# Conditioning matmuls of an adaptive FFN: batches 2 to 30 turned from "W stationary, 128 columns of x" to "x stationary, 512 columns of W"

## The chip, the cores and the metric

One NeuronCore of a Trainium2 chip runs the whole kernel. The metric is the device time of one execution, in microseconds (us). A batch here is one of 32 sequences of 128 tokens.

## What is computed

The reference, cut to what matters:

```python
B, S, D, I = 32, 128, 512, 1536
c = einsum('bsd,bdh->bsh', x, W[cat_ids]) + b[cat_ids][:, None, :]   # W: 64 x 512 x 512, f32
h = act_qdq(c)                       # 16-bit fake quantisation by the max over the whole tensor
up = act_qdq(h @ lpbq_dequant(w_up).T)
gate = act_qdq(h @ lpbq_dequant(w_gate).T)
sig = fixed_qdq_u16(sigmoid(gate))
gate = act_qdq(gate * sig)
o = act_qdq(gate * up)
return x + o @ lpbq_dequant(w_down).T
```

`act_qdq` needs the maximum over all tokens before it can quantise one of them. So each stage ends at a maximum, and the next stage starts behind it. The change touches only the first line, `c`, in float32.

## The kernel before, in words

The program is written by hand, engine by engine, with semaphores. All buffers have fixed places in SBUF. Stages follow each other: conditioning (`c`, 32 batches), gate projection, up projection, maxima of the product, down projection. In the last three TensorE multiplies float16 parts.

Conditioning works through the 32 batches in order, four to a chunk (`BPC` = 4, batch b = 4i + r). Its data path for one batch before the change:

- SP loads x of the batch into `x_ring` (L389, 256 KB) and the 512x512 W of its category into `w_ring` (L409, 1 MB). Both rings have four slots. The load of W into a slot waits for `cond_done` of the batch four before.
- TensorE (PE) turns x: `turn_x` (L801), four 128x128 float32 transposes into bank 4 or 5. ACT copies the result to SBUF: `copy_xt` (L579), into one of two `xt` slots; it waits for the transposes and for the matmuls of the batch two before, which read that slot.
- PE multiplies: `cond_matmul` (L815). For each of four output blocks m and four contraction blocks k, a 128x128 block of W is stationary and the 128 columns of `xt` move. The output has the hidden dimension on partitions and the sequence along the bank; that is the layout that the next stage needs. Bank r takes batch r of a chunk.
- DVE adds the bias out of the bank into `cond_head` (`add_bias`, L1121), and after each chunk takes the maximum (L1137).

PE's order is `turn_x` of the next batch, then `cond_matmul` of this one. Batches 0 and 1 have a form of their own (`cond_halves`, L838), because their W arrives in pieces, and the last batch finishes in two halves (its first half into bank 0, its second into bank 3), so that DVE can start on the first half (L1187, L1172).

The gate weights are prepared beside it. DVE takes block maxima of them during chunks 1 to 3 (L1150). Behind the last of these come the steps and reciprocals (L1071 to L1073), a maximum over the partitions on POOL (L562), and, in chunk 4 behind the bias of batch 16, the scale (`weight_scale`, L1079 to L1087), which raises `wscale_ready`. Each slot r of chunks 4 to 6 then has DVE quantise one slice (L1099, L1101) and ACT make its high part (`high_part`, L587) behind its `copy_xt`; DVE's `low_part` (L1107) follows a few slots later. Each engine works through its own queue strictly in the written order: in chunk 4, ACT's first `high_part` stands behind the `copy_xt` of batch 18 and ahead of that of batch 19. When all low parts are made, SP loads the up weights (L433), whose block maxima DVE takes early in the gate stage (L1292).

A float32 matmul or its weight load shows in the trace as two records, a float32 transpose as one, a float16 matmul as one.

Of the kernel before, what the change touches and what calls it, by code (L numbers as in the profile page):

```python
# [6 lines left out]
B, S, H = 32, 128, 512  # L7
# [4 lines left out]
P = 128  # L12
CHUNK = 512
CHUNKS = B * S // CHUNK
BPC = CHUNK // S
KH = H // P
# [23 lines left out]
HALVED = 2  # L40
# [15 lines left out]
def adaln_ffn(nc, x, cats, cond_w, cond_b, w_gate, w_up, w_down, out):  # L56
    f32, f16, i16 = mybir.dt.float32, mybir.dt.float16, mybir.dt.int16
    i32, u16, bf16 = mybir.dt.int32, mybir.dt.uint16, mybir.dt.bfloat16
    ALU, ACT, AX = mybir.AluOpType, mybir.ActivationFunctionType, mybir.AxisListType
# [7 lines left out]
    with ctx:  # L67
# [15 lines left out]
        bias_rows = place("bias_rows", 80 * K, [H], f32)  # L83
        onehot = place("onehot", 82 * K, [B], f32)
        xcode = place("xcode", 84 * K, [KH * CHUNK], i16)
        wd_tile = place("wd_tile", 88 * K, [INNER], f32)
        wq = place("wq", 80 * K, [512], i16)
        ramp = place("ramp", 94 * K, [32], f32)
# [48 lines left out]
        ident32 = place("ident32", C + 4608, [P], f32)  # L137
# [121 lines left out]
        def half_bank(r, m):  # L259

            return ((psum[0], psum[2], psum[3], wt_bank32), (psum[1], bias_bank, psum[0], wt_bank32))[r][m]

        def down_bank(h, r):

            if h == 0:
                return psum[r][:, :]
            if r < 2:
                return psum[BPC + r][:, :]
            if r == 2:
                return wt_bank[:, :, :, :].rearrange("p h k n -> p (h k n)").bitcast(f32)  # L270
            return bias_bank[:, :]
# [10 lines left out]
        def sem(name):  # L282
            return ctx.enter_context(nc.semaphore(name))
# [4 lines left out]
        w_in = [sem(f"w_in{n}") for n in range(BPC)]  # L288
# [6 lines left out]

        x_turned, x_copied = sem("x_turned"), sem("x_copied")
        cond_done, cond_copied = sem("cond_done"), sem("cond_copied")
        last_half_done, last_half_copied = sem("last_half_done"), sem("last_half_copied")

        w_rounded, w_stepped = sem("w_rounded"), sem("w_stepped")  # L300
# [268 lines left out]
        def _(act):  # L569
# [33 lines left out]
            def turn_wt(w, it, j):  # L603
                n = WSLICES * w + SLICES * it + j
                act.wait_ge(w_low, n + 1)
                for h in range(2):
# [3 lines left out]
                        dst = wt_down[:, h, 4 * j:4 * j + 4, bass.ds(it * P, P)]  # L610
                    act.dma_start(dst, wparts[:, j, h, :], transpose=True).then_inc(wt_ready[j], 16)

            def cond_chunk(i, first, weights=None):
                for r in range(BPC):
                    copy_xt(i, r, first)
                    if weights == 2 and r == 2:
                        act.wait_ge(wscale_ready, 1)
                    if weights is not None and r >= weights:
                        high_part(0, BPC * (i - 4) + r - 2, BPC * (i - 4) + r - 2, 0)

            cond_chunk(0, True)
            with act.Fori(1, 4) as i:
                cond_chunk(i, False)
            cond_chunk(4, False, 2)
            for i in range(5, CHUNKS - 1):
                cond_chunk(i, False, 0)
            for r in range(BPC):
                copy_xt(CHUNKS - 1, r, False)
                if r < 2:
                    high_part(0, WSLICES - 2 + r, WSLICES - 2 + r, 0)  # L630

# [152 lines left out]
        def _(pe):  # L784
# [9 lines left out]
            def turn_x(i, r, first):  # L794
                b = BPC * i + r
                pe.wait_ge(x_in[r], 16 * i + 16)
                if not first or r >= 2:
                    pe.wait_ge(x_copied, b - 1)
                by_part = x_ring[:, r, :].rearrange("s (p k) -> s k p", k=KH)
                for k in range(KH):  # L800
                    mm = nc.tensor.transpose(psum[4 + r % 2][:, k * S:(k + 1) * S], by_part[:, k, :], ident32[:, :])  # L801
                mm.then_inc(x_turned, 1)

            def cond_matmul(i, r, first, last=False, between=None):
                b = BPC * i + r
                pe.wait_ge(x_copied, b + 1)
                pe.wait_ge(w_in[r], 16 * i + 16)
                if not first:
                    pe.wait_ge(cond_copied, b - BPC + 1)
                if last:  # L810
                    pe.wait_ge(cond_copied, B - BPC + 1)
                for m in range(KH):
                    bank = psum[0] if last and m < KH // 2 else psum[r]
                    for k in range(KH):
                        mm = nc.tensor.matmul(bank[:, m * S:(m + 1) * S], w_ring[:, r, k, m * P:(m + 1) * P],  # L815
                                              xt[:, r % 2, k, :], start=(k == 0), stop=(k == KH - 1))
                    if last and m == KH // 2 - 1:
                        mm.then_inc(last_half_done, 1)
                    if between and m == KH // 2 - 1:
                        between()  # L820
                mm.then_inc(cond_done, 1)

            def cond_halves(r, between):
# [42 lines left out]
            def first_cond_chunk():  # L866
                cond_halves(0, sum_bias_and_turn)
                cond_halves(1, lambda: turn_x(0, 2, True))
                pe.wait_ge(cond_copied, 1)
                cond_matmul(0, 2, True, False, lambda: turn_x(0, 3, True))  # L870
                cond_matmul(0, 3, True, False, lambda: turn_x(1, 0, False))

            def cond_chunk(i, first, last):
                for r in range(BPC):
                    if r < BPC - 1:
                        turn_x(i, r + 1, first)
                    elif not last:
                        turn_x(i + 1, 0, False)
                    cond_matmul(i, r, first, last and r == BPC - 1)

            turn_x(0, 0, True)
            spare_matmuls(5)
            first_cond_chunk()
            pe.wait_ge(cond_copied, HALVED)
            with pe.Fori(1, CHUNKS - 1) as i:
                cond_chunk(i, False, False)
            cond_chunk(CHUNKS - 1, False, True)

            def tile_matmul(i, c, n, wt, first):

# [144 lines left out]
        def _(dve):  # L1035
# [73 lines left out]

            def add_bias(i, r):  # L1110
                b = BPC * i + r
                dve.wait_ge(cond_done, b + 1)
                if isinstance(i, int) and b < HALVED:
                    for m in (0, 3, 1, 2):
# [66 lines left out]
            for half in range(2):  # L1181
                ks = slice(half * KH // 2, (half + 1) * KH // 2)
                if half == 0:
                    dve.wait_ge(last_half_done, 1)
                else:
                    dve.wait_ge(cond_done, B)
                V.tensor_tensor(cond_last[:, 0, ks, old:CHUNK],  # L1187
                                psum[half * (BPC - 1)][:, ks.start * S:ks.stop * S].rearrange("p (k s) -> p k s", s=S),
                                bias[:, B - 1, ks].unsqueeze(2).to_broadcast([P, KH // 2, S]),
                                ALU.add).then_inc(cond_copied if half else last_half_copied, 1)  # L1190
# [370 lines left out]
```

## Time and profile before

| | |
|---|---|
| median of 3 runs | 953.36 us (953.29 to 953.40) |
| the profiled execution | 953.2 us |
| its span, first to last instruction | 951.4 us |
| PE busy | 891.1 us, 94% |
| DVE busy | 643.4 us, 68% |
| ACT busy | 415.4 us, 44% |
| mean granted clock of TensorE | 0.971 of full speed |

Times in the rows are us from the span's start. A row of the timeline gives the start, the time to the end of the last of xN merged instructions, the engine, the line, the operation, out<-in, and in square brackets the idle time before it with what ended it. "Mean" or median durations of single instructions are in ns. PE matmuls overlap, so a group of n at pace p with single duration d lasts (n-1)p + d. PEld is the weight load, SPq and ACTq are the engines' DMA issues.

### The profile page before, as it was taken

How to read it: one execution, taken by the hardware profiler on the slowest of the kernel's cores; microseconds unless marked ns; L12 is line 12 of the kernel's file. 1: busy time of each engine (PE TensorE's matmuls, PEld its weight loads, DVE VectorE, ACT ScalarE, POOL GpSimd, SP SyncE). 2: the span in 40 equal slices, each digit the busy share in tenths (PEclk: the TensorE clock that was granted, in tenths of full speed). 3: DMA queues.
4: the chain of work that ended last, by engine and by line, in shares of the span. 5: the costliest groups of instructions: out<-in, count | busy, mean ns of one | idle time of the engine just before them, and what ended most of it. 6: DMA issues, size and time to landing. Idle time of an engine off the chain costs nothing.

```text
span 951.4 us, 12951 instructions
## 1 busy us (share of the span) xinstructions
PE 891.1 (94%) x4733; PEld 478.2 (50%) x4733; DVE 643.4 (68%) x760; ACT 415.4 (44%) x449; POOL 3.1 (0%) x12
## 2 busy tenths in 40 slices
PE   9999999999999999999999999980079999999998
PEld 7999994444444444444444444430034444444445
DVE  2448769654576444289898889669999877765511
ACT  1112233333223232399797872229875444454000
POOL 0000000000000000000000000000000000000000
PEclk9999999999999999999999999995589999999999
DMA  8999974744574334599999735999968899987231
GB/s 309 410 403 345 323 243 120 209 161 142 174 247 133 128 125 123 202 347 422 422 377 381 255 130 210 408 421 414 417 274 302 314 346 339 345 299 284 89 111 45
DMA packets 87573, 255.66 MB, mean 269 GB/s; under 512 B 37682, under 2 KB 37938, under 8 KB 83698
## 3 DMA queue, kind: packets, MB, share of 16 engines
q1 hardware_dynamic: 46898, 198.73, 55.8%
q10 hardware_dynamic: 40640, 56.51, 17.4%
q8 instruction: 17, 0.28, 0.1%
q14 instruction: 18, 0.15, 0.0%
HBM read 173.94 MB, written 73.66 MB: 260 GB/s over the span
## 4 chain that ended last, share of the span: by engine, by line
PE 91%; issue 6%; DMA 1%; ACT 1%; DVE 0%; ACTq 0%; SPq 0%; POOLq 0%; POOL 0%; DVEq 0%
PE bank L903 16%; PE bank L907 16%; PE bank L904 16%; PE bank L815 11%; PE bank L942 6%; PE bank L940 6%; PE bank L941 6%; PE bank L801 2%; PE bank L950 1%; PE wt_bank L942 1%; PE wt_bank L940 1%; PE wt_bank L941 1%; PE bias_bank L942 1%; PE bias_bank L940 1%; PE bias_bank L941 1%
## 5 line engine op out<-in xcount | busy, mean ns | idle before, releaser
L651 ACT ACTIVATE stage<-bank 128x512 f32<-128x512 f32 x186 | 108.2, 593 | 217.5 <-PE bank L907 161.9
L1225 DVE TENSOR_REDUCE tile_max<-stage 128x1 f32<-128x1536 f32 (+1 forms) x62 | 108.4, 1748 | 33.5 <-ACT stage L651 30.6
L903 PE MATMUL bank<-xq_head,wt_up 128*128 x336 | 127.4, 379 | 0.2 <-ACT stage L651 0.2
L903 PE MATMUL bank<-xq_head,wt_gate 128*128 (+1 forms) x336 | 127.4, 379 | 0.0
L907 PE MATMUL bank<-xq_head,wt_gate 128*128 (+1 forms) x336 | 127.4, 379 | 0.0
L904 PE MATMUL bank<-xq_head,wt_up 128*128 x336 | 127.3, 379 | 0.0
L907 PE MATMUL bank<-xq_head,wt_up 128*128 x336 | 127.3, 379 | 0.0
L904 PE MATMUL bank<-xq_head,wt_gate 128*128 (+1 forms) x336 | 127.3, 379 | 0.0
L815 PE MATMUL bank<-xt,w_ring 128*128 128x128 f32 x960 | 112.2, 275 | 0.0
L815 PEld LDWEIGHTS bank<-xt,w_ring 128*128 128x128 f32 x960 | 109.9, 192 | 0.1
L1107 DVE SCALAR_TENSOR_TENSOR wparts<-wf,scal,wparts 128x512 f16<-128x512 f32 (+1 forms) x31 | 23.1, 749 | 72.3 <-ACT wparts L587 72.3
L940 PE MATMUL bank<-wt_down,o_even 128*128 128x512 f16 x168 | 63.7, 379 | 0.0
L941 PE MATMUL bank<-wt_down,o_even 128*128 128x512 f16 x168 | 63.7, 379 | 0.0
L942 PE MATMUL bank<-wt_down,o_even 128*128 128x512 f16 x168 | 63.7, 379 | 0.0
L579 ACT ACTIVATE xt<-bank 128x512 f32<-128x512 f32 x32 | 19.1, 596 | 97.4 <-PE bank L801 97.4
L1494 DVE SCALAR_TENSOR_TENSOR y_out<-bank,scal,x_res 128x512 f32<-128x512 f32 x24 | 17.9, 747 | 64.0 <-PE bank L942 61.5
L1017 PE MATMUL bank<-wt_down 128*128 128x512 f16 x12 | 4.5, 556 | 54.3 <-DVE o_max L1419 54.3
L1419 DVE CUSTOM_DVE_ANT_0 junk<-act_codes,umag 128x1536 bf16<-128x1536 int16 x32 | 53.9, 1752 | 1.3 <-ACT umag L745 1.3
L693 ACT ACTIVATE code<-gate_ring,scal 128x1536 int16<-128x1536 f32 x32 | 50.3, 1571 | 10.3 <-DMA gate_ring<-gate_scratch 5.4
L1474 DVE SCALAR_TENSOR_TENSOR ocode<-act_codes,scal,ocode 128x1536 int16<-128x1536 int16 x30 | 54.3, 1811 | 0.3
L907 PEld LDWEIGHTS bank<-xq_head,wt_gate 128*128 128x128 f16 x336 | 32.9, 98 | 40.5 <-DVE xq_head L1212 1.3
L903 PEld LDWEIGHTS bank<-xq_head,wt_up 128*128 128x128 f16 x336 | 32.9, 98 | 40.3 <-ACT stage L651 0.7
(235 smaller groups left out, 1370.9 us busy)
## 6 DMA issues: line engine op xcount, KB each, us to landing
up_ring<-up_scratch SPq DMA_DIRECT2D x54, 768.0 KB, 7.2
w_ring<-in_L_cond_W_dram SPq DMA_DIRECT2D x30, 1024.0 KB, 7.5
gate_scratch<-stage ACTq DMA_DIRECT2D x32, 768.0 KB, 3.3
gate_ring<-gate_scratch SPq DMA_DIRECT2D x32, 768.0 KB, 8.0
up_scratch<-stage ACTq DMA_DIRECT2D x30, 768.0 KB, 6.6
product_scratch<-prod_ring SPq DMA_DIRECT2D x19, 768.0 KB, 6.5
back_ring<-product_scratch SPq DMA_DIRECT2D x19, 768.0 KB, 13.0
gate_even<-gate_scratch SPq DMA_DIRECT2D x16, 768.0 KB, 8.1
```

What stands on the lines that cost most here:

```text
L651: nc.scalar.activation(stage[:, q % 2, n % PIECE_TILES, :], up_bank(i, n), ACT.Copy)\
L693: nc.scalar.activation(code[:, j % 2, :], gate_ring[:, j % RING, :], ACT.Copy, scale=k_g)\
L815: mm = nc.tensor.matmul(bank[:, m * S:(m + 1) * S], w_ring[:, r, k, m * P:(m + 1) * P], xt[:, r % 2, k, :], start=(k == 0), stop=(k == KH ...
L903: nc.tensor.matmul(bank, w_hi, x_hi, start=(k == 0), stop=False)
L904: nc.tensor.matmul(bank, w_lo, x_hi, start=False, stop=False)
L907: mm = nc.tensor.matmul(bank, w_hi, x_lo, start=False, stop=(k == KH - 1))
L940: nc.tensor.matmul(bank, o_hi, wt_down[:, 0, k, :], start=(k == 0), stop=False)
L941: nc.tensor.matmul(bank, o_hi, wt_down[:, 1, k, :], start=False, stop=False)
L942: return nc.tensor.matmul(bank, o_lo, wt_down[:, 0, k, :], start=False, stop=(k == NT - 1))
L1225: V.tensor_reduce(tile_max[:, side, bass.ds(Q * i + q, 1)], stage[:, q % 2, :, :].rearrange("p t c -> p (t c)"), AX.X, ALU.max, apply_abso ...
L1419: V.tensor_tensor_reduce(junk[:, k % 2, :], act_piece(max_piece(k)), umag[:, k % MSLOTS, :], 1.0, 0.0, ALU.mult, ALU.max, o_max[:, k:k + 1 ...
L1474: V.scalar_tensor_tensor(out=ocode[:, q % 2, :], in0=act_piece(n), scalar=k_o, in1=ocode[:, q % 2, :], op0=ALU.mult, op1=ALU.mult).then_in ...
```

## The change

For batches 2 to 30 the roles in the matmul are exchanged. `cond_matmul` makes x stationary (four blocks k) and moves 512 columns of W, so four matmuls of 512 columns take the place of sixteen of 128. The product then has the sequence on partitions, so two steps are added: ACT copies it to SBUF (`copy_y`, new line L624, two `y_cond` slots), and PE turns it with four 128x128 transposes (`turn_y`, L850) into bank 2 or 3. DVE's bias add now reads that bank and waits for `y_turned`. The products alternate between banks 0 and 1 (batch 2 uses bank 3). Batches 0, 1 and 31 keep the old form.

```diff
+        y_cond = place("y_cond", 84 * K, [2, H], f32)
...
+        def cond_bank(b_first, r):
+
+            return psum[3] if b_first and r == HALVED else psum[r % 2]
...
+            def copy_y(i, r, first):
+                b = BPC * i + r
+                act.wait_ge(cond_done, b + 1)
+                if not first:
+                    act.wait_ge(y_turned, b - HALVED - 1)
+                nc.scalar.activation(y_cond[:, r % 2, :], cond_bank(first, r)[:, :], ACT.Copy).then_inc(y_copied, 1)
+
+            def copy_y_before(i, r):
+
+                copy_y(i if r else i - 1, (r - 1) % BPC, False)
...
                 for r in range(BPC):
                     copy_xt(i, r, first)
+                    if first and r > HALVED:
+                        copy_y(0, r - 1, True)
+                    elif not first and isinstance(i, int) and i == 1 and r == 0:
+                        copy_y(0, BPC - 1, True)
+                    elif not first:
+                        copy_y_before(i, r)
...
-            def cond_matmul(i, r, first, last=False, between=None):
+            def cond_matmul(i, r, first, between=None):
                 b = BPC * i + r
+                bank = cond_bank(first, r)
                 pe.wait_ge(x_copied, b + 1)
                 pe.wait_ge(w_in[r], 16 * i + 16)
-                if not first:
-                    pe.wait_ge(cond_copied, b - BPC + 1)
...
+                if first:
+                    pe.wait_ge(cond_copied, b - 1)
+                else:
+                    pe.wait_ge(y_copied, b - HALVED - 1)
+                for k in range(KH):
+                    mm = nc.tensor.matmul(bank[:, :], xt[:, r % 2, k, :], w_ring[:, r, k, :],
+                                          start=(k == 0), stop=(k == KH - 1))
+                    if between and k == 0:
+                        between()
+                mm.then_inc(cond_done, 1)
+
+            def turn_y(i, r):
+                b = BPC * i + r
+                pe.wait_ge(y_copied, b - HALVED + 1)
+                pe.wait_ge(cond_copied, b - 1)
                 for m in range(KH):
...
+                    mm = nc.tensor.transpose(psum[2 + r % 2][:, m * S:(m + 1) * S],
+                                             y_cond[:, r % 2, m * P:(m + 1) * P], ident32[:, :])
+                mm.then_inc(y_turned, 1)
...
-            def cond_chunk(i, first, last):
+            def cond_chunk(i, last):
                 for r in range(BPC):
                     if r < BPC - 1:
-                        turn_x(i, r + 1, first)
+                        turn_x(i, r + 1, False)
                     elif not last:
                         turn_x(i + 1, 0, False)
-                    cond_matmul(i, r, first, last and r == BPC - 1)
+                    if last and r == BPC - 1:
+                        turn_y(i, r - 1)
+                        last_cond_matmul()
+                        continue
+                    cond_matmul(i, r, False)
+                    turn_y(i if r else i - 1, (r - 1) % BPC)
...
             def add_bias(i, r):
...
+                dve.wait_ge(y_turned, b - HALVED + 1)
                 V.tensor_tensor(cond_chunk_at(i)[:, :, :, r * S:(r + 1) * S].rearrange("p a k s -> p (a k) s"),
-                                psum[r][:, :].rearrange("p (k s) -> p k s", k=KH),
+                                psum[2 + r % 2][:, :].rearrange("p (k s) -> p k s", k=KH),
```

`last_cond_matmul` holds the old sixteen matmuls for batch 31, in banks 1 and 3 in place of 0 and 3.

Rows of the order in which instructions stand on an engine follow. On PE, one batch inside the loop over chunks 1 to 6, before the change (`xt` is x turned, `ident_98` the identity):

```order
L815 MATMUL bank<-xt,w_ring 128x128 [waits cond_copied]
L815 MATMUL bank<-xt,w_ring 128x128 x15
L801 MATMUL bank<-ident_98,x_ring 128x128 [waits x_copied,x_in2]
L801 MATMUL bank<-ident_98,x_ring 128x128 x3
L806 REGISTER_ALU
L809 REGISTER_ALU [waits w_in1,x_copied]
```

and in the changed program:

```order
L839 MATMUL bank<-w_ring,xt 128x512 [waits y_copied]
L839 MATMUL bank<-w_ring,xt 128x512 x3
L847 ISA
L850 MATMUL bank<-ident_99,y_cond 128x128 [waits cond_copied,y_copied]
L850 MATMUL bank<-ident_99,y_cond 128x128 x3
L826 MATMUL bank<-ident_99,x_ring 128x128 [waits x_copied,x_in2]
L826 MATMUL bank<-ident_99,x_ring 128x128 x3
```

Sixteen matmuls became four wide ones, and four transposes of the batch before stand behind them, ahead of those of the next x.

On PE at the end of the stage, in the changed program (batch 30, then 31; `wparts` belongs to the next stage):

```order
L839 MATMUL bank<-w_ring,xt 128x512 [waits y_copied,w_in2,x_copied]
L839 MATMUL bank<-w_ring,xt 128x512 x3
L850 MATMUL bank<-ident_99,y_cond 128x128 [waits cond_copied,y_copied]
L850 MATMUL bank<-ident_99,y_cond 128x128 x3
L850 MATMUL bank<-ident_99,y_cond 128x128 [waits cond_copied,y_copied]
L850 MATMUL bank<-ident_99,y_cond 128x128 x3
L863 MATMUL bank<-xt,w_ring 128x128 [waits w_in3,x_copied]
```

Before, batch 31 followed batch 30 with nothing between; now the products of batches 29 and 30 are both turned there.

On ACT in chunk 4, in the changed program, from the copy of x of batch 18 on:

```order
L585 ACTIVATE xt<-bank 128x512 [waits cond_done,x_turned]
L624 ACTIVATE y_cond<-bank 128x512 [waits y_turned,cond_done]
L593 ACTIVATE wparts<-wf,scal 128x512 [waits w_stepped,wscale_ready]
L585 ACTIVATE xt<-bank 128x512 [waits cond_done,x_turned]
L624 ACTIVATE y_cond<-bank 128x512 [waits y_turned,cond_done]
L593 ACTIVATE wparts<-wf,scal 128x512 [waits w_stepped]
```

The `y_cond` rows are new; the first `wparts` row still stands ahead of the copy of x of batch 19 and waits for `wscale_ready`.

## Rows read from the trace of the kernel before

**Rows 1.** The page: busy times, the clock granted in 40 slices, the chain.

```profile
PE 891.1 (94%) x4733; PEld 478.2 (50%) x4733; DVE 643.4 (68%) x760; ACT 415.4 (44%) x449; POOL 3.1 (0%) x12
...
PEclk9999999999999999999999999995589999999999
...
PE 91%; issue 6%; DMA 1%; ACT 1%; DVE 0%; ACTq 0%; SPq 0%; POOLq 0%; POOL 0%; DVEq 0%
```

**Rows 2.** Waits of PE over the whole span: who, for whom, total, times, longest.

```profile
PE bank L1017 <- DVE o_max L1419: 54.3, 1, 54.3
...
PE bank L838 <- DMA w_ring<-in_L_cond_W_dram: 0.6, 1, 0.6
```

**Rows 3.** Windows: PE, PEld, DVE, ACT, POOL busy, clock, DMA share, GB/s.

```profile
17.00:25.00 8.00, 8.00 (x72) 7.95 (x71) 1.82 (x5) 1.19 (x2) 0.00 (x0) 1.00 1.02 415
...
45.00:65.00 20.00, 20.00 (x180) 20.00 (x179) 8.52 (x8) 2.98 (x5) 0.00 (x0) 1.00 1.03 410
...
85.00:105.00 20.00, 20.00 (x180) 20.00 (x180) 17.21 (x25) 6.81 (x12) 0.00 (x0) 1.00 0.93 325
```

**Rows 4.** Timeline of PE, 73 to 87 us.

```profile
73.90 0.64 PE L801 MATMUL bank<-ident,x_ring 128*128 128x128 f32 x4
74.38 3.74 PE L815 MATMUL bank<-xt,w_ring 128*128 128x128 f32 x32
...
86.06 0.64 PE L801 MATMUL bank<-ident,x_ring 128*128 128x128 f32 x4
86.54 0.72 PE L815 MATMUL bank<-xt,w_ring 128*128 128x128 f32 x5
```

**Rows 5.** Single durations by line: ns min/median/max, first and last start.

```profile
L815 PEld LDWEIGHTS bank<-xt,w_ring x960: 186/192/202, 17.1 to 138.0; 128*128 128x128 f32 x192
L815 PE MATMUL bank<-xt,w_ring x960: 275/275/348, 17.1 to 138.2; 128*128 128x128 f32 x192
...
L801 PEld LDWEIGHTS bank<-ident,x_ring x128: 195/211/220, 4.9 to 130.9; 128*128 128x128 f32 x128
...
L861 PE MATMUL bias_bank<-onehot,bias_rows x8: 272/272/293, 9.4 to 10.2; 64*128 64x32 f32 x8
...
L855 PE MATMUL bank<-ident,wparts x32: 219/219/219, 139.2 to 140.9; 128*128 128x128 f16 x32
```

**Rows 6.** Timeline of PE at 9 us, 139 us and 145 us.

```profile
9.43 1.07 PE L861 MATMUL bias_bank<-onehot,bias_rows 64*128 64x32 f32 x8
...
139.16 1.95 PE L855 MATMUL bank<-ident,wparts 128*128 128x128 f16 x32
...
145.05 0.38 PE L903 MATMUL bank<-xq_head,wt_gate 128*128 128x512 f16 x1
...
149.37 0.38 PE L907 MATMUL bank<-xq_head,wt_gate 128*128 128x512 f16 x1
```

**Rows 7.** Timelines of DVE and ACT, 73 to 87 us.

```profile
74.10 0.69 DVE L1121 TENSOR_TENSOR cond_head<-bank,bias 128x512 f32<-128x512 f32 x1 [3.36 <-PE bank L815]
...
83.67 0.15 DVE L1087 COPY scal<-scal 128x1 f32<-128x1 f32 x1
...
83.86 0.72 ACT L587 ACTIVATE wparts<-wf,scal 128x512 f16<-128x512 f32 x1 [4.63 <-DVE scal L1087]
84.48 0.58 ACT L579 ACTIVATE xt<-bank 128x512 f32<-128x512 f32 x1
```

**Rows 8.** Timeline of DVE, ACT and PE at the stage's end, 126 to 142 us.

```profile
131.12 7.31 PE L815 MATMUL bank<-xt,w_ring 128*128 128x128 f32 x64
131.32 0.60 ACT L579 ACTIVATE xt<-bank 128x512 f32<-128x512 f32 x1 [3.46 <-PE bank L801]
...
134.90 0.69 DVE L1121 TENSOR_TENSOR cond_last<-bank,bias 128x512 f32<-128x512 f32 x1 [2.70 <-PE bank L815]
...
138.54 0.42 DVE L1187 TENSOR_TENSOR cond_last<-bank,bias 128x256 f32<-128x256 f32 x1 [0.25 <-PE bank L815]
```

**Rows 9.** The load of the up weights: its issue, time to landing, and first reader.

```profile
132.22 0.40 SPq L433 DMA_DIRECT2D wf<-in_L_ffn_w_up_dram x1
...
DMA to landing us min/median/max: 12.2/12.2/12.2
...
147.53 6.55 DVE L1292 TENSOR_REDUCE wstep<-wf 128x192 f32<-128x6144 f32 x1
```

**Rows 10.** PE's first matmul behind a wait for DVE, timeline at 141 us.

```profile
141.33 0.43 DVE L1212 TENSOR_TENSOR xq_head<-xcode,xq_head 128x512 f16<-128x512 int16 x1
...
141.87 0.38 PE L907 MATMUL bank<-xq_head,wt_gate 128*128 128x512 f16 x1
```

More of the change, by code:

```diff
@@ L297, in adaln_ffn @@
         cond_done, cond_copied = sem("cond_done"), sem("cond_copied")
+        y_copied, y_turned = sem("y_copied"), sem("y_turned")
         last_half_done, last_half_copied = sem("last_half_done"), sem("last_half_copied")
@@ L621, in _ @@
             cond_chunk(0, True)
-            with act.Fori(1, 4) as i:
+            cond_chunk(1, False)
+            with act.Fori(2, 4) as i:
                 cond_chunk(i, False)
@@ L628, in _ @@
                 copy_xt(CHUNKS - 1, r, False)
+                copy_y_before(CHUNKS - 1, r)
                 if r < 2:
@@ L802, in turn_x @@
                 mm.then_inc(x_turned, 1)
-            def cond_matmul(i, r, first, last=False, between=None):
+            def cond_matmul(i, r, first, between=None):
                 b = BPC * i + r
+                bank = cond_bank(first, r)
                 pe.wait_ge(x_copied, b + 1)
                 pe.wait_ge(w_in[r], 16 * i + 16)
-                if not first:
-                    pe.wait_ge(cond_copied, b - BPC + 1)
-                if last:
-                    pe.wait_ge(cond_copied, B - BPC + 1)
-                for m in range(KH):
-                    bank = psum[0] if last and m < KH // 2 else psum[r]
+                if first:
[8 more added lines that the diff above has]
+                mm.then_inc(cond_done, 1)
@@ new lines, in turn_y, with last_cond_matmul @@
+            def turn_y(i, r):
+                b = BPC * i + r
+                pe.wait_ge(y_copied, b - HALVED + 1)
+                pe.wait_ge(cond_copied, b - 1)
+                for m in range(KH):
+                    mm = nc.tensor.transpose(psum[2 + r % 2][:, m * S:(m + 1) * S],
+                                             y_cond[:, r % 2, m * P:(m + 1) * P], ident32[:, :])
+                mm.then_inc(y_turned, 1)
+            def last_cond_matmul():
+                pe.wait_ge(x_copied, B)
+                pe.wait_ge(w_in[BPC - 1], 16 * CHUNKS)
+                for m in range(KH):
+                    if m == KH // 2:
+                        pe.wait_ge(cond_copied, B - HALVED)
+                    bank = psum[1] if m < KH // 2 else psum[BPC - 1]
@@ L814, in cond_matmul @@
                     for k in range(KH):
-                        mm = nc.tensor.matmul(bank[:, m * S:(m + 1) * S], w_ring[:, r, k, m * P:(m + 1) * P],
-                                              xt[:, r % 2, k, :], start=(k == 0), stop=(k == KH - 1))
-                    if last and m == KH // 2 - 1:
+                        mm = nc.tensor.matmul(bank[:, m * S:(m + 1) * S], w_ring[:, BPC - 1, k, m * P:(m + 1) * P],
+                                              xt[:, (BPC - 1) % 2, k, :], start=(k == 0), stop=(k == KH - 1))
@@ L818, in cond_matmul @@
+                    if m == KH // 2 - 1:
                         mm.then_inc(last_half_done, 1)
-                    if between and m == KH // 2 - 1:
-                        between()
                 mm.then_inc(cond_done, 1)
@@ L868, in first_cond_chunk @@
                 cond_halves(1, lambda: turn_x(0, 2, True))
-                pe.wait_ge(cond_copied, 1)
-                cond_matmul(0, 2, True, False, lambda: turn_x(0, 3, True))
-                cond_matmul(0, 3, True, False, lambda: turn_x(1, 0, False))
-            def cond_chunk(i, first, last):
+                cond_matmul(0, 2, True, lambda: turn_x(0, 3, True))
+                cond_matmul(0, 3, True, lambda: turn_x(1, 0, False))
+                turn_y(0, 2)
+            def cond_chunk(i, last):
                 for r in range(BPC):
                     if r < BPC - 1:
-                        turn_x(i, r + 1, first)
+                        turn_x(i, r + 1, False)
                     elif not last:
                         turn_x(i + 1, 0, False)
-                    cond_matmul(i, r, first, last and r == BPC - 1)
+                    if last and r == BPC - 1:
[4 more added lines that the diff above has]
+                    turn_y(i if r else i - 1, (r - 1) % BPC)
             turn_x(0, 0, True)
@@ L883, in _ @@
             first_cond_chunk()
-            pe.wait_ge(cond_copied, HALVED)
             with pe.Fori(1, CHUNKS - 1) as i:
-                cond_chunk(i, False, False)
-            cond_chunk(CHUNKS - 1, False, True)
+                cond_chunk(i, False)
+            cond_chunk(CHUNKS - 1, True)
             def tile_matmul(i, c, n, wt, first):
@@ L1111, in add_bias @@
                 b = BPC * i + r
-                dve.wait_ge(cond_done, b + 1)
                 if isinstance(i, int) and b < HALVED:
+                    dve.wait_ge(cond_done, b + 1)
                     for m in (0, 3, 1, 2):
@@ L1187, in _ @@
                 V.tensor_tensor(cond_last[:, 0, ks, old:CHUNK],
-                                psum[half * (BPC - 1)][:, ks.start * S:ks.stop * S].rearrange("p (k s) -> p k s", s=S),
+                                psum[BPC - 1 if half else 1][:, ks.start * S:ks.stop * S].rearrange("p (k s) -> p k s", s=S),
                                 bias[:, B - 1, ks].unsqueeze(2).to_broadcast([P, KH // 2, S]),
```

## The prediction

> **What bounds the kernel now.** I read the page first. PE is busy for 94% of the span and makes up 91% of the chain that ended last, and its clock is at full speed in all of the first 27 of 40 slices [rows 1]; the conditioning stage, up to 138 us, lies in the first six. Then the waits of PE: one long one, 54.3 us in the maxima stage, far from this change, and before 140 us hardly anything, 0.6 us for the first W [rows 2]. The windows show PE busy for 8.00 of 8 us and 20.00 of 20 us in this stage [rows 3]. So conditioning is bound by TensorE, and so is the gate stage behind it. What PE gets longer or shorter here moves the end one for one, and other engines count only where they make PE wait.
>
> The PE timeline gives the beat. Transposes of x start at 73.90 and, three batches later, at 86.06: 4.053 us a batch, of which the four transposes take 0.476 (73.90 to 74.38 is 0.48) and the 32 records of the sixteen matmuls the rest, 3.577 us [rows 4], or 111.7 ns a record. That is also (3.74 - 0.275) / 31.
>
> **Term 1, the matmuls.** 29 batches (2 to 30) exchange 32 records of 128 moving columns for 8 records of 512. The product of columns and records is the same, 4096; the question is what a float32 column costs. The nearest rows are in float16: 128 columns go at (1.95 - 0.219) / 31 = 55.8 ns, 512 columns at (149.37 - 145.05) / 20 = 216 ns [rows 5, 6]. Between them lies 160 ns for 384 columns, so 0.417 ns a column and 2.4 ns a record. The float32 record of 128 columns takes 111.7, twice 55.8: it looks like two passes of its columns. Two passes of 512 are 2 x 216 = 432 ns, and a batch is 8 x 0.432 = 3.456 us, 0.12 less than now. That is the value I take, because it needs nothing but rows at this clock and explains 111.7 to the nanosecond. The bounds are 8 x 0.216 = 1.73 us (one pass; rival 1) and 8 x 4 x 0.1117 = 3.57 us (nothing saved).
>
> Something speaks for the lower bound. The bias sum has float32 records with only 32 moving columns, and they go at (1.07 - 0.272) / 7 = 114 ns, no faster than those of 128 [rows 5, 6]. So a float32 weight load has a floor of its own near 112 ns, and the narrow matmuls of today could stand on that floor rather than on their columns. The single duration argues the other way, 275 ns against 219 in float16, 56 more, the size of one more pass [rows 5]; but the one of 32 columns has 272 as well, so it is a weak witness. The Trainium skill ("TensorE: Matmul & The Clock Gate", on LDWEIGHTS) puts a weight load at its columns over 1.2 GHz, 107 ns for 128, which by itself would favour wide moving operands; the same skill ("FP8 and Floating Point Precision", on the PE's number formats) says that true float32 takes four passes through the array. By the first alone this term would be the one-pass value, by the second the two passes a record that I take; no run here separates them yet.
>
> **Term 2, the transposes of y.** 29 x 4 float32 transposes of 128x128 are added on PE. Those of x take 119 ns each (0.476 / 4). Their stationary operand is read with a stride of four elements, and its load takes 211 ns where that of a contiguous block takes 192 [rows 5]; blocks of `y_cond` are contiguous, so 112 ns, or 0.447 a batch, is the value, with 0.476 as its upper bound.
>
> Terms 1 and 2 together: -0.12 + 0.447 = +0.325 us a batch (new beat 4.38), times 29 = **+9.4 us**. With the upper bounds of both, 29 x 0.476 = 13.8; with the transposes at 112 ns and no cost besides the bare columns (8 x 0.427 = 3.41) it is 8.2.
>
> **What is hidden.** ACT's 29 new copies, 0.60 us each by the same form [rows 7], run while PE multiplies the next batch (3.46 us); ACT then has 1.2 us of work a batch, 1.9 with a high part, of 4.38. Without that cover each would cost up to 0.6. PE's turn of batch b-1 stands behind the matmuls of batch b, so its copy had 3.4 us. DVE keeps its instructions but gets each bias add a beat later. Its load in chunks 4 to 6 is 17.21 of 20 us [rows 3], 86%, and falls with the longer beat. The same 1.31 MB a batch (1.57 with a gate slice) now have 4.38 us in place of 4.05. Two banks for products and two for turned ones suffice at these lags.
>
> **Term 3, the later bias at the weight scale.** DVE runs without a pause from the bias of batch 15 (74.10) to the scale (83.67 + 0.15), then ACT makes the first high part (83.86) and only then copies x of batch 19, done at 85.06 [rows 7]. Now PE needs it at 86.54 [rows 4]; a copy that ends at 85.06 would let PE start some 0.15 later (in the gate stage DVE's end at 141.76 gives PE's start at 141.87 [rows 10], and a float32 load starts 0.1 ahead of its matmul), so 1.3 us are spare. With the change, the bias of batch 15 waits for `turn_y(15)`, which stands behind the matmuls of batch 16: one new beat, 4.38, plus 0.45 later, 4.83 in all. The chain behind it is unbroken, so the copy of batch 19 slips 4.83. PE's own need for it slips by three longer beats and one `turn_y`, 3 x 0.325 + 0.447 = 1.42. The stall is 4.83 - 1.42 - 1.33 = **+2.1 us**, once. After it DVE has caught up (a slot of chunk 4 costs it 2.8 us of 4.38), and high parts lag two slots behind their quantising, so it does not return.
>
> **Term 4, the stage's end.** Batch 31 now waits for `turn_y(30)`, which waits for ACT's copy of batch 30, behind which little else stands on PE. Copy: 0.04 after the matmuls end, 0.60 long, some 0.15 to PE: 0.80 after the end. PE would otherwise be there, with batch 29 turned, 0.29 after the end (its records start 0.59 - 0.43 = 0.16 ahead of that end, plus 0.447). **+0.5 us**. Behind it nothing changes: DVE has 3.64 us between the bias of batch 30 and the second half of batch 31 (134.90, 138.54), with 0.25 idle [rows 8], and still has 3.6. SP's load of the up weights, behind the last low part, is issued 3.0 us before the stage's end instead of 6.3. It landed at 132.2 + 12.2 = 144.4 for a reader at 147.5 [rows 9], and now comes about level with it; a few tenths on DVE, which then idles before PE needs anything.
>
> **Sum.** 9.4 + 2.1 + 0.5 = +12.0 us on the profiled execution's 953.2 (span 951.4 and 1.8 around it), 965.2; the median, 953.36, is 0.16 higher, so **965.4 us**. A measurement of this kernel can tell 0.2%, 1.9 us, from no change.
>
> **Rivals.**
>
> 1. *One pass a record* (the other side, faster). Today's matmuls stand on the weight-load floor, and a wide record takes 216 ns. PE's batch is then 0.476 + 1.73 + 0.447 = 2.65 us, and the transfers bind: 1.31 MB, 1.57 with a gate slice (12 batches), at 410 GB/s [rows 3] are 3.2 and 3.83 us. 12 x 3.83 + 17 x 3.2 against 29 x 4.053 saves 17 us; the stall of term 3 grows to some 4, since the chain on DVE doesn't shorten; with the end, about 941.5. It decides as soon as a wide record is under 380 ns, where 8 records save what the transposes and terms 3 and 4 cost (0.447 + 2.6 / 29 = 0.54 a batch). For it: the 114 ns at 32 columns. Against: the exact doubling of 55.8. Chance 8%.
> 2. *The lag hurts more than once*: turns or copies wait each batch, or each chunk's maximum (2.3 us on DVE) delays a high part and with it the next x. Against it are the orders: the lags are a full batch. Three more stalls like term 3 would give 972. Chance 5%.
> 3. *The clock falls* in the 2 us in which PE now stands still in chunk 4. Where PE stood for 54 us the clock went to half [rows 1, 2]; for gaps of 2 us there is no row. Some 3 us of work at half speed would add 3: 968. Chance 7%.
> 4. *Float32 wide records save nothing* against 111.7 x 4: 29 x 0.12 = 3.5 more, 969. Chance 8%. That everything cancels to within 0.2%: 1%.
>
> **How the numbers follow.** The forecast as worked out, with terms 2 and 3 a little up or down, has 71%, and the rest is as given. The range takes the lower ends of terms 1 to 3 (8.2 + 1.2 + 0.3, 963) and reaches up to rivals 3 and 4, 969.5; it leaves out rival 1, most of rival 2 and some margin. Faster by over 0.2% is rival 1 and its weaker forms, 8%; within 0.2%, 1%; slower 91%.
>
> **What would show it.** Records of `cond_matmul`: 8 a batch at about 432 ns (216: rival 1; 447: rival 4). Transposes of y at 112 ns. A beat of 4.38 us. One PE wait of about 2 us for `xt` in chunk 4, and one of 0.5 us for `y_cond` at the end; the clock still at full speed. Stages behind unchanged in length. A beat below 4.05 would refute the whole of it.

## The result, and the profile after

The changed kernel takes 966.83 us, median of four runs (965.42, 966.61, 967.04, 967.50), against 953.33 before: a ratio of 1.014, 95% interval 1.0122 to 1.0158. It is slower by 13.5 us. Four more runs, beside the first experiments, gave 965.02, 965.39, 965.60 and 967.83. The eight runs fall into two groups, 965.02 to 965.60 and 966.61 to 967.83, some 2 us apart; what sets them apart is the main finding below.

The profiled execution of the changed kernel took 967.5 us, its span 965.6. Its page:

```profile
PE 902.0 (93%) x4153; PEld 430.8 (45%) x4153; DVE 643.0 (67%) x760; ACT 431.3 (45%) x478; POOL 3.1 (0%) x12
...
PE 89%; issue 6%; DMA 2%; DVE 1%; ACT 1%; ACTq 0%; SPq 0%; POOLq 0%; POOL 0%; DVEq 0%
...
L839 PE MATMUL bank<-w_ring,xt 128*128 128x512 f32 x232 | 106.3, 601 | 1.9 <-ACT xt L585 1.9
```

Against [rows 1] PE lost 580 records but is busy 10.9 us longer: fewer records, more busy time (1.8 us of it from the lower clock below). There are 232 records of the wide matmul, 8 for each of 29 batches.

The timeline of PE, one beat (matmuls of a batch, turn of the product before, turn of the next x):

```profile
77.69 3.60 PE L839 MATMUL bank<-w_ring,xt 128*128 128x512 f32 x8
81.12 0.60 PE L850 MATMUL bank<-ident,y_cond 128*128 128x128 f32 x4
81.56 0.64 PE L826 MATMUL bank<-ident,x_ring 128*128 128x128 f32 x4
82.04 3.60 PE L839 MATMUL bank<-w_ring,xt 128*128 128x512 f32 x8
```

From 77.69 to 82.04 are 4.35 us (mean of 14 beats: 4.353; before 4.053, [rows 4]): 3.44 for the matmuls, 0.44 for the transposes of y, 0.48 for those of x. The durations of the single wide record, ns min/median/max:

```profile
L839 PE MATMUL bank<-w_ring,xt x232: 592/592/1061, 16.7 to 145.5; 128*128 128x512 f32 x116
```

So the pace of wide records is (3.60 - 0.592) / 7 = 429.7 ns.

The waits of PE over the whole span:

```profile
PE bank L1067 <- DVE o_max L1470: 54.7, 1, 54.7
PE bank L839 <- ACT xt L585: 1.9, 1, 1.9
PE bank L1000 <- DVE o_even L1502: 1.4, 1, 1.4
PE bank L813 <- DVE spare L1097: 1.2, 1, 1.2
PE bank L953 <- ACT stage L676: 1.1, 1, 1.1
PE bank L850 <- ACT y_cond L624: 0.3, 1, 0.3
```

The second line is the forecast wait for `xt` in chunk 4, the last the one for `y_cond` at the end of the stage. The fifth is longer than before: it lies at 422 us in the up stage and was 0.2. Around the wait in chunk 4, the timeline of PE:

```profile
90.27 0.64 PE L826 MATMUL bank<-ident,x_ring 128*128 128x128 f32 x4
92.78 5.40 PE L839 MATMUL bank<-w_ring,xt 128*128 128x512 f32 x8 [1.87 <-ACT xt L585]
98.02 0.60 PE L850 MATMUL bank<-ident,y_cond 128*128 128x128 f32 x4
```

and the windows (PE, PEld, DVE, ACT, POOL busy, granted clock, DMA share, GB/s):

```profile
91.00:93.00 2.00, 0.22 (x1) 0.22 (x2) 1.90 (x6) 1.48 (x3) 0.00 (x0) 1.00 0.87 299
93.00:95.00 2.00, 2.00 (x4) 0.84 (x4) 1.71 (x3) 1.31 (x3) 0.00 (x0) 0.64 0.95 388
95.00:97.00 2.00, 2.00 (x3) 0.78 (x3) 0.00 (x0) 0.00 (x0) 0.00 (x0) 0.50 0.07 26
97.00:99.00 2.00, 2.00 (x12) 1.31 (x11) 0.34 (x1) 0.78 (x2) 0.00 (x0) 1.00 0.00 0
```

The matmuls of batch 19 would have started at 90.75 and started at 92.78, 2.03 us late. Then the same eight records took 5.40 us instead of 3.60: the clock was granted at 0.50, 1.2 GHz, from shortly after PE had started again, and was back at 1.00, 2.4 GHz, by 97. That is 1.8 us on top of the stall. In the profiled execution of the later four (965.39 us, the low group) the same wait of 1.87 us stands there, the clock stays at 1.00, and the batch takes 3.70. Its timeline of PE and a window:

```profile
93.01 3.70 PE L839 MATMUL bank<-w_ring,xt 128*128 128x512 f32 x8 [1.87 <-ACT xt L585]
```

```profile
93.00:95.00 2.00, 1.99 (x5) 1.03 (x6) 1.94 (x4) 1.54 (x3) 0.00 (x0) 1.00 0.94 391
```

The account of the profiled execution, from the two traces: 29 beats of 4.353 against 4.053 are 8.7 us; the stall 2.0; the lower clock 1.8; the end of the stage 0.47 (the turn of y of batch 30 starts at 146.76 instead of 145.90 + 0.44, and takes 0.05 longer); 0.36 less at the start, where batch 2 begins at 16.72 instead of 17.08. That is 12.6, and the first gate matmul moved by 12.7 (141.44 to 154.13). The up stage added 0.9 (its wait), the maxima stage 0.4 and what follows it 0.2. Together 14.2, the difference of the spans.

### The profile page after: what moved, and what is told of

Its sections match the earlier page's. It is cut to its first block, busy times and chain, and to the rows that moved or that the text cites. A ratio compares the mean times of both kernels' runs of the same rounds, so it can differ in the third digit from the quotient of the medians.

```text
span 965.6 us, 11877 instructions
## 1 busy us (share of the span) xinstructions
PE 902.0 (93%) x4153; PEld 430.8 (45%) x4153; DVE 643.0 (67%) x760; ACT 431.3 (45%) x478; POOL 3.1 (0%) x12
## 4 chain that ended last, share of the span: by engine, by line
PE 89%; issue 6%; DMA 2%; DVE 1%; ACT 1%; ACTq 0%; SPq 0%; POOLq 0%; POOL 0%; DVEq 0%
PE bank L953 16%; PE bank L957 16%; PE bank L954 16%; PE bank L839 10%; PE bank L992 6%; PE bank L991 6%; PE bank L990 6%; PE bank L826 1%; PE bank L850 1%; PE bank L1000 1%; PE wt_bank L992 1%; PE wt_bank L990 1%; PE wt_bank L991 1%; PE bias_bank L992 1%; PE bias_bank L990 1%
## 5 line engine op out<-in xcount | busy, mean ns | idle before, releaser
L839 PE MATMUL bank<-w_ring,xt 128*128 128x512 f32 x232 | 106.3, 601 | 1.9 <-ACT xt L585 1.9
L839 PEld LDWEIGHTS bank<-w_ring,xt 128*128 128x128 f32 x232 | 42.6, 194 | 44.3 <-issue 42.2
L1172 DVE TENSOR_TENSOR cond_head<-bank,bias 128x512 f32<-128x512 f32 x26 | 17.9, 689 | 57.5 <-PE bank L850 57.5
L1067 PE MATMUL bank<-wt_down 128*128 128x512 f16 x12 | 4.5, 550 | 54.7 <-DVE o_max L1470 54.7
L789 ACT ACTIVATE ocode<-up_ring,scal 128x1536 int16<-128x1536 f32 x31 | 48.4, 1562 | 14.0 <-DVE o_odd_head L1535 7.9
L1525 DVE SCALAR_TENSOR_TENSOR ocode<-act_codes,scal,ocode 128x1536 int16<-128x1536 int16 x30 | 54.3, 1810 | 0.4
L624 ACT ACTIVATE y_cond<-bank 128x512 f32<-128x512 f32 x29 | 17.3, 597 | 77.2 <-PE bank L839 77.2
```

What stands on the lines that cost most here:

```text
L839: mm = nc.tensor.matmul(bank[:, :], xt[:, r % 2, k, :], w_ring[:, r, k, :], start=(k == 0), stop=(k == KH - 1))
L1525: V.scalar_tensor_tensor(out=ocode[:, q % 2, :], in0=act_piece(n), scalar=k_o, in1=ocode[:, q % 2, :], op0=ALU.mult, op1=ALU.mult).then_in ...
```

## The experiments

Each was run with its own runs of the kernel before on the same chip (medians 953.28, 953.31 and 953.19 in the three groups).

**e1: take the stall away.** In the changed kernel, ACT's first high part and its wait for the scale go one slot later:

```diff
-                    if weights == 2 and r == 2:
+                    if weights == 2 and r == 3:
                         act.wait_ge(wscale_ready, 1)
-                    if weights is not None and r >= weights:
+                        high_part(0, 0, 0, 0)
+                        high_part(0, 1, 1, 0)
+                    if weights == 0:
                         high_part(0, BPC * (i - 4) + r - 2, BPC * (i - 4) + r - 2, 0)
```

> The changed kernel, but ACT's first high part (and its wait for the weight scale) stands one slot later in chunk 4, behind the copies of x of batch 19 and of the product of batch 18. Theory: the 2.0 us stall goes, and with it the 1.8 us that batch 19 took longer at a granted clock of 0.5, since the clock fell only because PE stood still. So the beat stays 4.35 us through chunk 4, the clock stays 1.00 there, and the time falls by 3.8 us from a profiled execution's 967.5, to about 963.5. Rival: the clock falls there whatever PE does (2.0 us less, 965.5). Second rival: the wait for the scale only moves to batch 20 (copy of x of batch 20 late; no gain).

Measured: 963.46 us (963.02 to 963.62), ratio 1.0108 (1.0092 to 1.0123). No wait for `xt` is left among PE's waits, the clock is 1.00 throughout chunk 4, and the runs agree within 0.6 us. The timeline of PE at batch 19, and its window:

```profile
90.81 3.60 PE L841 MATMUL bank<-w_ring,xt 128*128 128x512 f32 x8
```

```profile
92.00:94.00 2.00, 2.00 (x6) 0.90 (x5) 1.97 (x4) 1.40 (x3) 0.00 (x0) 1.00 0.92 382
```

With the stall the lower clock is gone too. Which of the two brings the other, the next two runs test.

**e2 and e3: the stall alone, in the kernel before.** Five or eight idle copies on ACT ahead of the copy of x of batch 19:

```diff
...
+                    if weights == 2 and r == 3:
+                        for n in range(5):
+                            nc.scalar.activation(y_idle[:, :], spare[:, :], ACT.Copy).then_inc(idled, 1)
+                            act.wait_ge(idled, n + 1)
                     copy_xt(i, r, first)
...
```

> The kernel before, with five idle copies of 512 elements (about 0.65 us each with their waits) on ACT ahead of the copy of x of batch 19, so that PE stands still some 2 us there, as in the changed kernel; nothing else is changed. Theory: a stall of about 2 us alone brings the lower clock: 953.3 + 2 + 1 to 2 = 956.5, at least in some runs, which then spread by 1 to 2 us. Rival: the lower clock belongs to the wide matmuls or the transposes of the changed kernel: 955.3 in every run, clock 1.00.

> The same with eight idle copies: PE stands still about 4 us. Theory: the clock falls in every run: 953.3 + 4 + 1.8 or a little more = 959 to 960. Rival (the clock has to do with the changed instructions): 957.3.

Measured: e2 955.05 us (954.56 to 955.80 in 11 runs), 1.77 more than before, with a wait of 1.73. e3 959.27 us (958.29 to 959.37), 6.0 more, with a wait of 3.72. The timelines of PE behind the waits, e2:

```profile
88.50 3.84 PE L821 MATMUL bank<-xt,w_ring 128*128 128x128 f32 x32 [1.73 <-ACT xt L581]
```

and e3, with its windows:

```profile
90.38 5.47 PE L821 MATMUL bank<-xt,w_ring 128*128 128x128 f32 x32 [3.72 <-ACT xt L581]
```

```profile
90.00:92.00 2.00, 1.62 (x12) 1.62 (x13) 0.00 (x0) 2.00 (x4) 0.00 (x0) 0.89 0.63 236
92.00:94.00 2.00, 2.00 (x12) 2.00 (x11) 0.00 (x0) 0.03 (x1) 0.00 (x0) 0.50 0.04 14
```

My expectation for e2 (a lower clock at least in some runs) failed: the trace has the clock at 1.00, the highest of the 11 runs lies only 0.75 us above their median, and the standstill of 1.73 us cost just itself. In e3 the lower clock came, and the batch took 1.73 us longer. So a standstill of 3.72 us brings it without any wide matmul. Whether the wide matmuls or the turns of the product have a share in it behind a standstill of 1.87 us is not shown: no run with narrow matmuls stood for just as long. Over the profiled executions: PE stood for 0.89 us (e8), 1.60 us (e7) and 1.73 us (e2) with the clock at 1.00 after it, for 1.87 us twice, once with and once without the lower clock, for 3.72 us with it.

**e4: the changed kernel again,** beside these three.

> The changed kernel as it is, on the same chip as the three others. Theory: its runs spread by up to 2 us (965.4 to 967.5), because the clock falls or not behind the stall and for how long differs from run to run; the fastest is near 965.4, which is the sum worked out without a clock term. Rival: the spread comes from DMA landings later on, and the profile's stretch at the lower clock is the same in every run.

Measured: 965.50 us, runs 965.39, 967.83, 965.02, 965.60. The first is profiled and has the clock at 1.00. Between this trace and the one of 967.5 lie 2.0 us, of which the matmuls of batch 19 are 1.7 (5.40 against 3.70) and PE's wait in the maxima stage 0.4 (54.7 against 54.3). The mean granted clock of each run speaks for the same split: it is 0.970 in the four runs from 966.61 up, 0.972 in 965.02, 965.39 and 965.60, and 0.971 in 965.42; some 3.6 us at half clock in 965 are a difference of 0.002. Alone it does not prove it (one run of e7 has 0.970 where the others have 0.972, at the same time), and only one of the slower four has a trace. That each of them fell for the same reason stays inferred.

**e5: the wide matmuls alone,** in the kernel before. The product is neither copied nor turned back, so what goes on is laid out wrongly and the values are not the reference's:

```diff
+                if not last:
+                    for k in range(KH):
+                        mm = nc.tensor.matmul(psum[r][:, :], xt[:, r % 2, k, :], w_ring[:, r, k, :],
+                                              start=(k == 0), stop=(k == KH - 1))
...
```

> The kernel before with the wide matmuls alone in batches 2 to 30: 4 of 512 columns with x stationary in place of 16 of 128; no copy by ACT, no transposes of the product, so the product goes on with the sequence on partitions (values are not the reference's, this step is left out). Theory (two passes a record): 8 records of 429 ns take 3.435 us against 3.577: beat 3.91 us, 29 x 0.14 = 4.1 us faster, 949.2. If the narrow form had stood on a floor of the weight load far above its columns, the beat would be far lower; that is excluded by the changed kernel's own trace. Rival: without the transposes between them the wide matmuls uncover a wait for x or for W; then 951 to 953.

Measured: 948.73 us (948.50 to 949.97), ratio 0.9957 (0.9943 to 0.997): 4.6 us faster. Its beat:

```profile
83.64 3.60 PE L814 MATMUL bank<-w_ring,xt 128*128 128x512 f32 x8
87.07 0.63 PE L801 MATMUL bank<-ident,x_ring 128*128 128x128 f32 x4
87.54 3.60 PE L814 MATMUL bank<-w_ring,xt 128*128 128x512 f32 x8
```

From 83.64 to the next 87.54 are 3.90 us (mean of 25 beats: 3.906), 0.147 less than before; 29 of them are 4.3. This is all that the wide form gives here.

**e6: narrower still.** The kernel before, each matmul cut into two of 64 columns (64 records a batch):

```diff
+                        for c in range(2):
+                            for k in range(KH):
+                                at = m * S + c * S // 2
+                                mm = nc.tensor.matmul(psum[r][:, at:at + S // 2], w_ring[:, r, k, m * P:(m + 1) * P],
+                                                      xt[:, r % 2, k, c * S // 2:(c + 1) * S // 2],
...
```

> The kernel before with every matmul of batches 2 to 30 cut into two of 64 columns: 64 records a batch. If a float32 record is paid by its columns alone, it takes 2 x (26.7 + 2.4) = 58 ns, a batch 3.7 us, and the time is some 4 us above that of before, 957. If the weight load has a floor of 112 to 114 ns, as the bias sum's records of 32 columns say, a batch takes 64 x 0.113 = 7.2 us and the kernel 29 x 3.65 = 106 us more, 1059. My theory is the floor, that is, at 128 columns load and columns are tied.

Measured: 1055.80 us, ratio 1.108 (1.1063 to 1.1097). The timeline of PE:

```profile
63.02 7.26 PE L817 MATMUL bank<-xt,w_ring 128*128 128x64 f32 x64
70.12 0.68 PE L801 MATMUL bank<-ident,x_ring 128*128 128x128 f32 x4
```

7.10 us / 64 = 111 ns a record, the same as for 128 columns. Half the columns buy nothing: a float32 pair of load and matmul went no faster than some 111 ns, with 64 columns as with 128. The Trainium skill ("TensorE: Matmul & The Clock Gate", section "LDWEIGHTS (loading the stationary operand)") gives a load as its columns over 1.2, in ns; for 128 that is an estimate of 107 ns, and the 111 ns of this run are near it.

**e7: the added steps alone.** The changed kernel with sixteen narrow matmuls again in `cond_matmul`, its copies and turns of the product kept. What is turned is laid out wrongly then, and the values are not the reference's:

```diff
+                for m in range(KH):
                     for k in range(KH):
-                    mm = nc.tensor.matmul(bank[:, :], xt[:, r % 2, k, :], w_ring[:, r, k, :],
-                                          start=(k == 0), stop=(k == KH - 1))
+                        mm = nc.tensor.matmul(bank[:, m * S:(m + 1) * S], w_ring[:, r, k, m * P:(m + 1) * P],
+                                              xt[:, r % 2, k, :], start=(k == 0), stop=(k == KH - 1))
...
```

> The changed kernel with the narrow matmuls put back (16 of 128 columns), but its copies by ACT and its transposes of the product kept, so that what is turned is laid out wrongly (values are not the reference's). Theory: this is the price of the added steps alone: beat 0.476 + 3.577 + 0.438 = 4.49 us, 29 x 0.438 = 12.7 us, with the stall in chunk 4 (1.9 us, since three beats are 0.42 longer) and its lower clock (0 to 1.8) and 0.45 at the end: 968.5 to 970.5, 4.1 us above the changed kernel. Rival: the wide form also bought ACT or DVE something, and the difference is not 29 x 0.142.

Measured: 968.28 us (968.07 to 968.34), ratio 1.0156 (1.0142 to 1.017), 15.0 more than before. The timeline of PE:

```profile
84.61 3.74 PE L840 MATMUL bank<-xt,w_ring 128*128 128x128 f32 x32
88.18 0.60 PE L851 MATMUL bank<-ident,y_cond 128*128 128x128 f32 x4
88.62 0.65 PE L826 MATMUL bank<-ident,x_ring 128*128 128x128 f32 x4
89.10 1.17 PE L840 MATMUL bank<-xt,w_ring 128*128 128x128 f32 x9
```

Its beat is 4.49 us (84.61 to 89.10; mean of 14 beats: 4.491), 0.438 above the kernel before, so 29 x 0.438 = 12.7; its wait in chunk 4 is 1.60 us, with the clock at 1.00, and the end of the stage is as in the changed kernel. It lies 2.8 above e4, not 4.1: the wide form's 4.1 less a longer stall (0.3) and less the up stage's extra 0.9, which e7 doesn't have.

**e8: contiguous blocks,** in the kernel before:

```diff
-                rows = cond_w[bass.ds(cat, 1), :, :].rearrange("a (p k) h -> p (a k) h", k=KH)
+                rows = cond_w[bass.ds(cat, 1), :, :].rearrange("a (k p) h -> p (a k) h", k=KH)
...
-                by_part = x_ring[:, r, :].rearrange("s (p k) -> s k p", k=KH)
+                by_part = x_ring[:, r, :].rearrange("s (k p) -> s k p", k=KH)
```

> The kernel before, but contraction block k takes rows 128k to 128k + 127 of W and the same columns of x, so that the blocks that are turned lie contiguously in x_ring (W then comes in rows of 2 KB in place of 8 KB a partition). Theory: the transposes of x go from 119 to 109 ns a record, like those of y_cond, 0.04 us a batch, 32 x 0.04 = 1.2 us faster: 952.1. Rival: the smaller pieces make the loads of W too slow (they already keep the DMA engines at a share of 1.0), PE waits for W, and it is slower by some us.

Measured: 953.24 us, ratio 1.0001 (0.9992 to 1.001). The transposes did get faster, but PE got a wait that it had not had, and DVE before it. The timelines of DVE and PE:

```profile
76.00 1.75 DVE L1150 TENSOR_REDUCE wstep<-wf 128x48 f32<-128x1536 f32 x1 [2.21 <-DMA wf<-in_L_ffn_w_gate_dram]
...
86.41 3.84 PE L815 MATMUL bank<-xt,w_ring 128*128 128x128 f32 x32 [0.89 <-ACT xt L579]
```

With rows of 2 KB the loads land later, W in a median of 9.7 us from its issue instead of 8.2 between 20 and 60 us. The gate weights come 2.2 us too late for DVE, the scale is late, and ACT's copy of x of batch 19 behind it stops PE: the stall of term 3 again, from another cause. Most of what was gained was given back there: the first gate matmul starts at 140.95, 0.5 us ahead of 141.44 before, and in e9, without this stall, at 139.98. The 0.5 went later, where PE waited longer for DVE, 0.2 in the maxima stage (54.5 against 54.3) and 0.6 behind it (1.7 against 1.1).

**e9: e8 with the edit of e1.**

> The kernel before with contiguous blocks (as in the run before this) and ACT's first high part one slot later. Theory: the transposes of x save 0.043 us a batch, 31 x 0.043 = 1.3 us; the DVE chain in chunk 4 is still some 2 us late, because the gate weights land later, but nothing that PE needs stands behind it any more, so the 0.9 us stall is gone: 952.0 us, faster than before by 0.14%. Rival: the late gate weights then stop another engine's work, or the smaller pieces make PE wait for W elsewhere; 953.3.

Measured: 951.60 us (951.13 to 952.07 in 11 runs), ratio 0.9983 (0.9974 to 0.9992). This version is 1.6 us faster than the kernel before. PE has no wait for `xt` any more, and its beat is 4.01 us in the timeline:

```profile
61.00 0.60 PE L803 MATMUL bank<-ident,x_ring 128*128 128x128 f32 x4
61.44 3.74 PE L817 MATMUL bank<-xt,w_ring 128*128 128x128 f32 x32
65.01 0.60 PE L803 MATMUL bank<-ident,x_ring 128*128 128x128 f32 x4
```

**e10: the copies doubled.** e1 with each copy of the product made twice (a wait ahead of the first copy is left out here):

```diff
...
+                nc.scalar.activation(spare[:, :], cond_bank(first, r)[:, :], ACT.Copy).then_inc(idled, 1)
                 nc.scalar.activation(y_cond[:, r % 2, :], cond_bank(first, r)[:, :], ACT.Copy).then_inc(y_copied, 1)
```

> The changed kernel with ACT's first high part one slot later, and every copy of the product made twice (first into a scratch tile, then as before), 29 more copies of about 0.65 us with their waits. Theory: the copies are covered by the next batch's matmuls, so only the last one, of batch 30, is seen: 963.5 + 0.65 = 964.1. Rival: the lag is shorter than I take it, and PE waits for y_cond or for the next xt in each batch: up to 29 x 0.6 = 17 us more, 981.

Measured: 964.49 us (963.80 to 964.65), ratio 1.0119, some 1.0 above e1. PE's only wait for `y_cond` is the last one, 0.7 us in place of 0.3:

```profile
143.98 0.66 PE L856 MATMUL bank<-ident,y_cond 128*128 128x128 f32 x4 [0.74 <-ACT y_cond L628]
```

Of the 29 added copies 28 make no wait on PE: the cover is real. The last one explains 0.5 us of the 1.0. Another 0.5 arose early: PE starts the matmuls of batch 4 at 26.02 here and at 25.51 in e1, with no wait listed for it, and its cause stays open; the beats behind it are 4.35 us in both.

**e11: the control,** the edit of e1 in the kernel before.

> The kernel before with ACT's first high part one slot later and nothing else. Theory: 1.3 us were spare there, PE never waited, so no change: 953.3. Rival: the later high parts delay DVE's low parts and the end of the stage; slower by up to 1 us.

Measured: 953.10 us, ratio 1.0 (0.9991 to 1.0009). The edit alone is neutral, so the gain of e9 over the kernel before (1.5 us against this run) is the contiguous blocks', which the edit lets through.

## Why the prediction was right, and where it was off

The direction and the range held: 965.4 forecast, 966.83 measured, in a range of 963 to 969.5. One step of it, on the clock, did not hold, and one on the later stages only in part. By its steps:

- **What binds.** Right. PE has no wait in batches 2 to 31 but the two forecast ones, and each 0.1 us of beat came out 29 times.
- **Term 1, matmuls.** Forecast 3.456 us a batch, measured 3.44. The value was right, one of its reasons was not. I read 111.7 ns at 128 columns as twice the float16 pace and called the match exact. e6 shows that 64 columns have the same pace, so a record of 128 does not tell what a column costs; floor and columns happen to be tied there. A wide record tells it: 429.7 ns for 512 columns, where 2 x 512 columns at 2.4 GHz are 427. Rival 1 was refuted by that, not by the doubling; that the value came out in spite of the reason is part luck. (By its own terms rival 1 comes to about 941, not 941.5.) The Trainium skill ("FP8 and Floating Point Precision", section "TensorE Precision Notes") says that true float32 takes four passes through the array. Two in each of the two records of a matmul would fit the 429.7.
- **Term 2, transposes of y.** Forecast 0.447, measured 0.438. The reason given for 0.447, a load of 192 ns, was off: the load takes 140. Together with term 1 +0.300 a batch, 8.7 us, where I had 9.4. e5 and e7 show both parts apart: -4.3 and +12.7.
- **What is hidden.** Right: ACT's copies are covered (e10), and PE waits for neither DVE's later bias adds nor for W in these batches of the changed kernel.
- **Term 3, the stall.** Forecast 2.1, measured 2.03. The chain was read right. e1 takes it away.
- **Term 4, the end.** Forecast 0.5, measured 0.47. The up weights landed 0.4 us after DVE was ready for them, without effect on PE.
- **The clock.** This was the step that failed: rival 3, to which I gave 7% for want of a row. In the trace of 967.5 the lower clock behind the stall costs another 1.8 us, and half of the eight runs lie in the slower group. I put it at 3, for 3 us of work at half speed; it was 1.8 us of work, half of one batch's matmuls, that took twice its time.
- **"Stages behind unchanged in length".** Not quite. The up stage is 0.9 to 1.0 us longer in four profiled executions (the changed kernel, e1, e4, e10) and not in the others. There ACT waits 1.22 us (1.19, 1.29 and 1.36 in e1, e4 and e10) instead of 0.24 for its second piece of the gate values, PE runs out of free banks at 422 us, and waits 1.1. Why that load lands later in these four stays open; e7, with the same copies and turns but narrow matmuls, waits 0.24. The 0.4 in the maxima stage is in one trace only (e4 has 54.3 for PE's wait, as before), where ACT waits up to 1.2 us for a load into `up_ring` that cost at most 0.3 before.

Without the clock term the sum was 965.4 and the lower group of runs lies at 965.0 to 965.6, but part of that is luck: 0.7 too much in the beats stands against 0.9 missed in the up stage.

## What to carry to other kernels

A wider moving operand saves only what a record costs above its columns. In float32 with 128x128 blocks that was 4% of the matmuls (0.14 of 3.58 us), and the turn that brings the layout back cost three times that; price the turn before the matmul. When a producer gets one stage of lag, walk through each strictly ordered queue behind it: here the whole stall came from one wait that stood ahead of a copy that PE needed, and moving it one slot was free. An experiment that removes a cost can uncover the next one at the same place, as in e8; try it again with that one taken away.

## What was not expected of the hardware

- A standstill of PE of 1.87 us was followed by a granted clock of 0.50 for most of the next batch in one execution and by none in another; 1.60 and 1.73 us by none, 3.72 us by it. The price was 1.7 to 1.8 us each time, nearly as much as the shorter stall itself. What decides it at 1.87 us is not shown.
- A float32 record goes at 111 ns with 64 columns, 114 with 32, 111.7 with 128, and 429.7 with 512.
- The weight load of a float32 transpose lasts 140 ns from a contiguous block (y_cond, and x in e8) and 211 from one with a stride of four, where that of a float32 matmul lasts 192 from a contiguous block. I had taken 192 for it. The pace differs less: 109 ns against 119.
